# Weight-block sums of the q/v products on GpSimd, and a new order of the products around them

### Which function is being tuned?

```python
# x: (2, 8192, 1024) f32; INV_SQRT2 = 0.7071...
qkv = x @ W_qkv.T + b_qkv                     # q: columns 0..1023, v: columns 2048..3071
q, v = heads(qkv[..., :1024]), heads(qkv[..., 2048:])       # 16 heads of 64
cq, cv = haar_wavedec(q, 3), haar_wavedec(v, 3)             # Haar transform along the tokens
prod = [cq[j] * wq[j] * cv[j] * wv[j] for j in range(3)] + [cq[3] * cv[3]]
a = prod[0]
for d in prod[1:]:
    a = haar_idwt_step(a, d)
x = layernorm(x + a @ W_out.T + b_out)
wg, wu, wd = w_gate / 127, w_up / 127, w_down / 127         # integer weights, 3072 hidden
x = layernorm(x + (silu(x @ wg.T) * (x @ wu.T)) @ wd.T)
```

### What was edited?

All sixteen calls of `slab_sum` move from VectorE's list to GpSimd's, between its DMA issues for the bias additions, of which the last eight and the first gate/up weight load change places with them. On VectorE `x2_sum(0)` now forms the Q4 operand from tiles 8 to 11 inside the loop at c == 6, and the next two `x2_sum` calls stand in front of `qv_product(14)`; `stats(11)` stands right behind `y1_add(11)`, and `y1_add(12)` in front of `x_sum(0, 0)`. On TensorE M1 comes before M3 in groups 1 to 7. Two of the x temporaries swap places.

```diff
--- before.py
+++ after.py
@@ -45,14 +45,15 @@
     return (4 if t <= 7 else (0, 6, 2, 4, 6, 0, 2, 4)[t - 8]) + n
 
 
-GRP_ORDER = ("M5", "N2", "M3", "M1", "Q4", "M7", "N6")
+GRP_ORDER = ("M5", "N2", "M1", "M3", "Q4", "M7", "N6")
+GRP_ORDER0 = ("M5", "N2", "M3", "M1", "Q4", "M7", "N6")
 GRP_AB = (6, 2, 0)
 GRP_CD = (0, 6, 2)
-X2_ORDER = ("M3", "Q4", "M1", "M7", "N6")
+X2_ORDER = ("Q4", "M3", "M1", "M7", "N6")
 
 
 def _grp_done(c, name):
-    return 7 * c + GRP_ORDER.index(name) + 1
+    return 7 * c + (GRP_ORDER if c else GRP_ORDER0).index(name) + 1
 
 
 def _grp_bank(c, which):
@@ -155,7 +156,7 @@
     a1 = at16("t_a1", o_t + 512, 512).rearrange("p (t i) -> p t i", i=64)
     qb = at16("t_q", o_t + 4096, 4 * TG)
     pr = at16("t_p", o_t + 8192, 2 * 1024)
-    x2t = [at16(f"t_x2t{i}", o_x1T + (8192, 12288, 0)[i], 2048).rearrange("p (k t) -> p k t", t=TG) for i in range(3)]
+    x2t = [at16(f"t_x2t{i}", o_x1T + (0, 12288, 8192)[i], 2048).rearrange("p (k t) -> p k t", t=TG) for i in range(3)]
     w6 = [at16(f"t_w6{i}", o_x1T + 4096 + 1024 * i, 512) for i in range(2)]
     pa = at32("t_pa", o_x1T + 6144, TG)
     p5 = at32("t_p5", o_t + 1536, TG)
@@ -382,6 +383,19 @@
                 e.wait_ge(s_gu, _gu_done(j - 2, "N6u"))
             e.dma_start(out=w[:, 3072:4096], in_=wgu_d[j % NQ][:, 3072:4096]).then_inc(s_wgu[j % 2], 16)
 
+        def slab_sum(c, i):
+            for si in range(2):
+                e.wait_ge(s_slab[2 * c + si], 16)
+            w = slab[:, 2048 * c:2048 * (c + 1)].rearrange("p (b f) -> p b f", f=512)
+            if i == 0:
+                e.tensor_tensor(out=w2_sums(c), in0=w[:, 1:3], in1=w[:, 3:4].to_broadcast([128, 2, 512]),
+                                op=ALU.add).then_inc(s_ws, 1)
+            else:
+                e.wait_ge(s_ws, 2 * c + 1)
+                e.wait_ge(s_proj, 2 * BLOCKS.index((c, 1)) + 2)
+                e.tensor_tensor(out=w[:, 1:3], in0=w[:, 1:3], in1=w[:, 0:1].to_broadcast([128, 2, 512]),
+                                op=ALU.add).then_inc(s_ws, 1)
+
         def rstd_pool(L):
             e.wait_ge(s_ag, _ln_pos(L) + 1)
             e.tensor_scalar(out=rs[:, _ln(L):_ln(L) + 1], in0=mv[:, 2 * _ln(L) + 1:2 * _ln(L) + 2], scalar1=EPS,
@@ -411,11 +425,19 @@
             slab_load(c)
         for kk in range(NCH):
             wo_load(kk)
-        for t in range(10):
+        for t in range(8):
             bias_add(t)
+        for c in range(3):
+            slab_sum(c, 0)
+            slab_sum(c, 1)
+        for c in range(4, NCH):
+            bias_add(2 * c)
+            bias_add(2 * c + 1)
+            slab_sum(c - 1, 0)
+            slab_sum(c - 1, 1)
+        slab_sum(7, 0)
+        slab_sum(7, 1)
         wgu_load(0)
-        for t in range(10, NT):
-            bias_add(t)
         wgu_load(1)
         e.wait_ge(s_half, 1)
         rstd_pool(11)
@@ -525,13 +547,16 @@
             if c > 0:
                 wout_half(c - 1, 0)
                 wout_half(c - 1, 1)
-            e.wait_ge(s_x2, 1)
             e.wait_ge(s_g5, c + 1)
-            group_product(c, "M3")
-            e.wait_ge(s_x2, 3)
+            if c == 0:
+                e.wait_ge(s_x2, 2)
+                group_product(c, "M3")
+                e.wait_ge(s_x2, 3)
             e.wait_ge(s_w6, c + 1)
             e.wait_ge(s_gw, c + 1)
             group_product(c, "M1")
+            if c > 0:
+                group_product(c, "M3")
             group_product(c, "Q4")
             e.wait_ge(s_x2, 4)
             e.wait_ge(s_gz, c + 1)
@@ -1052,19 +1077,6 @@
             e.tensor_tensor(out=dst[:, :, 16:128], in0=vsrc[:, :, 16:128], in1=qsrc[:, :, 16:128],
                             op=ALU.mult).then_inc(s_pv, 1)
 
-        def slab_sum(c, i):
-            for si in range(2):
-                e.wait_ge(s_slab[2 * c + si], 16)
-            w = slab[:, 2048 * c:2048 * (c + 1)].rearrange("p (b f) -> p b f", f=512)
-            if i == 0:
-                e.tensor_tensor(out=w2_sums(c), in0=w[:, 1:3], in1=w[:, 3:4].to_broadcast([128, 2, 512]),
-                                op=ALU.add).then_inc(s_ws, 1)
-            else:
-                e.wait_ge(s_ws, 2 * c + 1)
-                e.wait_ge(s_proj, 2 * BLOCKS.index((c, 1)) + 2)
-                e.tensor_tensor(out=w[:, 1:3], in0=w[:, 1:3], in1=w[:, 0:1].to_broadcast([128, 2, 512]),
-                                op=ALU.add).then_inc(s_ws, 1)
-
         def slab_difference(c):
             if c == 0:
                 e.wait_ge(s_hm, 2 * NT)
@@ -1073,10 +1085,10 @@
             e.tensor_tensor(out=w6[c % 2], in0=w2_block(c, 0), in1=w2_block(c, 3), op=ALU.subtract).then_inc(s_w6, 1)
 
         def x2_sum(i):
-            e.wait_ge(s_hev, 2 * NT)
+            e.wait_ge(s_hev, 2 * (12 if i == 0 else NT))
             if i >= 3:
                 e.wait_ge(s_x2, i)
-            out, a, b = ((x2t[1], x2_block(0, 1), x2_block(1, 1)), (x2t[2], x2_block(1, 0), x2_block(0, 0)),
+            out, a, b = ((x2t[2], x2_block(1, 0), x2_block(0, 0)), (x2t[1], x2_block(0, 1), x2_block(1, 1)),
                          (x2t[0], x2_block(0, 0), x2_block(1, 1)), (x2_block(1, 0), x2_block(1, 0), x2_block(1, 1)),
                          (x2_block(0, 1), x2_block(0, 0), x2_block(0, 1)))[i]
             e.tensor_tensor(out=out, in0=a, in1=b, op=ALU.subtract if i < 2 else ALU.add).then_inc(s_x2, 1)
@@ -1344,32 +1356,20 @@
             for i in range(2):
                 if 3 <= c < 7:
                     cast(2 * c + 2 + i)
+                if c == 6 and i == 1:
+                    x2_sum(0)
                 qv_product(2 * c + i)
             inverse(c, 0)
-            if c == 2:
-                for i in range(2):
-                    slab_sum(0, i)
-            elif c == 3:
-                for i in range(4):
-                    slab_sum(1 + i // 2, i % 2)
-            else:
-                for i in range(2):
-                    slab_sum(c - 1, i)
-        x2_sum(0)
-        for i in range(2):
-            slab_sum(6, i)
+        x2_sum(1)
+        x2_sum(2)
         qv_product(14)
         slab_difference(0)
-        x2_sum(1)
-        x2_sum(2)
         qv_product(15)
         group_pre(0)
         x2_sum(3)
         x2_sum(4)
         inverse(7, 0)
         slab_difference(1)
-        for i in range(2):
-            slab_sum(7, i)
         group_final(0, 0)
         for c in range(1, NCH):
             group_final(c - 1, 1)
@@ -1401,15 +1401,15 @@
         y1_add(10)
         x1_norm(7)
         y1_add(11)
+        stats(11, s_y1)
+        y1_add(12)
         x_sum(0, 0)
-        y1_add(12)
         x_sum(0, 1)
         x_sum(0, 2)
         y1_add(13)
         x_sum(0, 3)
         x_sum(0, 4)
         y1_add(14)
-        stats(11, s_y1)
         y1_add(15)
 
         for hh in range(2):
```

### What did one profiled run look like?

How to read it: one execution, slowest core, us unless ns; L and a number is a source line. 1 busy time by engine, 2 the same in 40 slices (tenths; PEclk the granted TensorE clock), 3 DMA queues, 4 the chain that set the end, 5 groups by cost and what they waited for, 6 DMA issues and landing times.

```text
span 632.4 us, 10506 instructions; the slowest of 8 cores (629.8 to 632.4 us)
## 1 busy us (share of the span) xinstructions
PE 612.3 (97%) x2916; PEld 283.2 (45%) x2973; DVE 501.5 (79%) x796; ACT 298.4 (47%) x632; POOL 86.7 (14%) x131
## 2 busy tenths in 40 slices
PE   6999999999999999999999999999999999999995
PEld 3655534444444444444444444444444444444443
DVE  2368787677977889889999997888887777899954
ACT  2535537666874554555553111255455555521212
POOL 2651000400001111011001101221100100011101
PEclk9999999999999999999999999999999999999999
DMA  8999994491512933113107031413321221001211
GB/s 186 223 236 232 157 157 81 107 160 68 101 33 113 366 133 122 67 67 132 69 1 134 0 135 51 149 67 135 122 78 68 97 103 68 1 1 45 89 68 66
DMA packets 35241, 67.82 MB, mean 107 GB/s; under 512 B 19184, under 2 KB 19184, under 8 KB 34672
## 3 DMA queue, kind: packets, MB, share of 16 engines
q0 software_dynamic: 13248, 46.14, 29.1%
q1 hardware_dynamic: 21648, 20.98, 11.2%
q10 hardware_dynamic: 288, 0.03, 0.0%
HBM read 45.12 MB, written 8.39 MB: 85 GB/s over the span
## 4 chain that ended last, share of the span: by engine, by line
PE 90%; DMA 4%; DVE 3%; issue 2%; SPq 0%; ACT 0%; DVEq 0%; POOL 0%; ACTq 0%; POOLq 0%
PE pb L642 45%; PE pb L649 21%; PE pb L544 8%; PE pb L509 7%; PE pb L479 6%; DMA t_xr<-xn 3%; PE pb L499 1%; PE pb L465 1%; DMA t_w<-wgu 1%; DVE t_x2t L1082 0%; SPq L323 0%; DVE t_xr L1307 0%; DVE t_bst L1123 0%; DVE t_w L1160 0%; DVE t_w L1156 0%
## 5 line engine op out<-in xcount | busy, mean ns | idle before, releaser
L642 PE MATMUL pb<-t_x1T,t_w 128*128 128x512 bf16 x750 | 172.9, 379 | 1.7 <-DVE t_w L1160 0.7
L642 PEld LDWEIGHTS pb<-t_x1T,t_w 128*128 128x128 bf16 x768 | 74.8, 98 | 92.1 <-issue 3.0
L649 PE MATMUL pb<-t_wd,t_h 128*128 128x512 bf16 x376 | 84.9, 379 | 0.4
L928 ACT ACTIVATE t_sg<-pb 128x512 f32<-128x512 f32 x96 | 57.1, 595 | 29.5 <-DVE pb L1288 29.5
L642 PE MATMUL pb<-t_tx,t_w 128*128 128x512 bf16 x283 | 65.5, 379 | 1.6 <-DVE pb L1281 1.1
L642 PE MATMUL pb<-t_x1n,t_w 128*128 128x512 bf16 x283 | 65.6, 379 | 0.3
L649 PE MATMUL pb<-t_tf,t_hs 128*128 128x512 bf16 (+1 forms) x296 | 64.9, 370 | 0.3
L649 PEld LDWEIGHTS pb<-t_wd,t_h 128*128 128x128 bf16 x384 | 37.5, 98 | 45.3
L544 PE MATMUL pb<-t_wo,t_mix 128*128 128x512 bf16 x251 | 56.3, 379 | 0.3
L380 POOL DMA_DIRECT2D t_w<-wgu x24 | 13.5, 561 | 266.7 <-PE pb L642 173.7
L479 PE MATMUL pb<-t_xh,t_slab 128*128 128x512 bf16 x201 | 45.3, 379 | 0.4
(11 more groups left out here) (120 smaller groups left out, 841.7 us busy)
## 6 DMA issues: line engine op xcount, KB each, us to landing
t_w<-wgu POOLq DMA_DIRECT2D x24, 768.0 KB, 4.0
t_xr<-xn SPq DMA_DIRECT2D x16, 512.0 KB, 14.4
t_xr<-bout POOLq DMA_DIRECT2D x16, 512.0 KB, 46.4
y<-t_yb SPq DMA_DIRECT2D x15, 512.0 KB, 2.7
t_w<-wgu POOLq DMA_DIRECT2D x24, 256.0 KB, 3.0
t_wd<-wd POOLq DMA_DIRECT2D x4, 1536.0 KB, 8.8
t_slab<-wq POOLq DMA_DIRECT2D x8, 256.0 KB, 14.0
t_slab<-wv POOLq DMA_DIRECT2D x8, 256.0 KB, 16.4
```

Of the source, the lines that this page charges most:

```text
L642: mm = e.matmul(pb[bank], w[:, 128 * kk:128 * (kk + 1)], x[:, kk, :], start=(opens and kk == 0), stop=(kk == 3), skip_group_check=True)
L649: mm = e.matmul(out, left[:, c], right[:, c], start=(opens and c == 0), stop=(c == NK - 1), skip_group_check=True)
L928: e.activation(out=sg[i], in_=pb[bank], func=AF.Silu, bias=0.0, scale=S_DEQ).then_inc(s_silu, 1)
```

### How fast was the old version?

| what | value |
|---|---|
| time, median of 3 runs | 633.87 us (633.71 to 634.6) |
| the profiled execution | 633.94 us, span 632.4 us on the slowest core |
| PE (TensorE matmul) busy | 612.3 us (97%) |
| DVE (VectorE) busy | 501.5 us (79%) |
| ACT (ScalarE) busy | 298.4 us (47%) |
| POOL (GpSimd) busy | 86.7 us (14%) |
| granted TensorE clock, slowest core | 0.998 |
| the chain that ended last | PE 90%, DMA 4%, DVE 3%, issue 2% |
| GpSimd's own addition in this kernel, 128x512 f32 (L397, x16) | 1312 ns mean |
| the two slab_sum steps on VectorE, 128x1024 bf16 (L1060, L1065, x8 each) | 685 ns and 692 ns mean |
| VectorE busy from 70 to 90 us | 17.20 of 20 us |
| start of the first and the last matmul of the groups (L509) | 79.8 us and 155.3 us |

### What did the forecast say?

TensorE was taken to bound the kernel (612.3 of 632.4 us busy), so only its gaps could be won: 1.4 + 1.3 + 0.2 + 1.0 = 3.9 us. With perhaps a few tenths of contention, 630.2 us was forecast, range 629.2 to 632.2.

### Did it help?

Run time went up by 2.9%.

The changed kernel takes 652.47 us (median of 4, 652.01 to 653.08) against 634.02 us before; the ratio is 1.029, with a 95% interval of 1.0278 to 1.0302. It is 18.5 us slower, where 3.7 us less had been forecast.

A forecast was written before the change was run, and what follows sets the result against it.

The forecast's parts named there:

- sixteen weight sums would cost nothing on GpSimd: On GpSimd from 41 us on: 2.6 us each, 42 us for sixteen, finished near 85 us, needed by group 7 at 147 us.
- may cost a few tenths: Around group 0: some contention between GpSimd's and VectorE's accesses, not priced by the rows, might cost a few tenths of a us.
- The rival to the forecast: GpSimd needs 7.5 us per sum, the sixteenth ends at 161 us, group 7 stands 13 us: 643 us; chance of slower 0.04.
- Group 0: VectorE's subtraction for M1 comes at about 81.7 us, so M1 starts near 82.5 instead of 83.92: 1.4 us off.
- M7 behind M1: Groups 1 to 7: M1 a product earlier gives ScalarE's copy 0.86 us more; M7's wait of 0.18 us goes, 1.3 us together.
- Group 1: Ahead of group 1's M1, whose subtraction was late too: a further 0.2 to 0.3 us saved.
- The first gate/up M1: Start of the feed-forward part: its 1.06 us wait for VectorE's last addition, behind tile 11's statistics, shrinks by 1.0 us.

### Why was the prediction wrong?

The prediction was that sixteen weight sums would cost nothing on GpSimd, since that engine had room and their results are needed late, and that the time saved on VectorE and a better order would take 3.9 us of waits from TensorE; 630.2 us were forecast, 652.47 measured.

**The main cause.** While GpSimd adds two SBUF operands, a VectorE addition with both inputs in SBUF does not finish until GpSimd's ends, and TensorE waits for what stands behind it in VectorE's list. Twelve GpSimd additions whose output nothing reads, put into the kernel before with nothing else taken from VectorE, made it 651.85 us beside 634.56 on the same chip: 17.3 us from contention alone. The move of the sums alone gave 653.69 us (one execution), and the change without the move 633.18 us. In the changed kernel a 128x128 bf16 addition of the inverse transform, 0.22 us long before, took 1.06 to 1.29 us on average. The Trainium skill, in "SBUF — State Buffer", section "SBUF: two separate sides", says of the port pair that VectorE and GpSimd share that it is "an **exclusive lock**, not a bandwidth split": whichever starts first holds it for its whole instruction, a GpSimd one, or a VectorE one that runs in a 2-port performance mode or, against a GpSimd one that reads SBUF, has two SBUF inputs. The trace agrees: the VectorE addition that began at 43.25 us ended at 45.40, 0.08 us after GpSimd's, and the q/v product with one input in PSUM kept its 0.61 us.

**How 18.5 us come of it.** The six sums of chunks 0 to 2 run back to back from about 35 to 52 us, and beside them six of the inverse transform's additions last 1.3 to 4.2 us each, 14.3 us together, where such an addition took 0.2 to 0.4 us before. The q/v products stand behind these in VectorE's list, and TensorE, whose next block needs their PSUM bank, stood idle for 3.4 and 5.7 us, 9.1 in all. Just before group 0, beside the last four sums, four more additions last 1.7 to 2.4 us, and there TensorE waited 2.6 and 2.5 us, for an x sum and for the subtraction, where it had waited 1.3. These waits are 12.9 us more than before. The granted clock fell to 0.50, that is from 2.4 to 1.2 GHz, while TensorE stood idle for the 5.7 us, and again in the idle time at group 0. The 24 matmuls from 51.38 us on took 8.1 us and the 24 from 99.91 us on 7.8, where 24 at the full clock take 5.2: 5.5 us together. This core had started the blocks 1.4 us earlier than the one shown before, by its input loads. 12.9 + 5.5 - 1.4 = 17.0 us stand against 18.4 that are measured at the first matmul of the output projection (107.67 us against 89.27). Of the rest, 0.7 us is a wait for ScalarE's copy at 84.38 us that the kernel before does not have; the other 0.7 us was not traced.

**The step that failed** is the sentence that contention between the two engines "may cost a few tenths". It was named, not priced, and taken for a small slowdown; with the move of the sums alone it measured 19 us. GpSimd's busy share, 14%, said that the engine had room; it did not say that VectorE could work meanwhile. Before the change VectorE was busy for 12.3 of the 20 us from 30 to 50 us and for 17.2 of those from 70 to 90, and 39.0 us of GpSimd additions (21.6 + 17.4) had to go somewhere beside it.

The trace of the kernel before held the price already, in its feed-forward part, where GpSimd adds f32 tiles (L397) and VectorE bf16 ones (L1188). From a timeline, and the durations of all sixteen GpSimd additions (shortest, median, longest, in ns):

```profile
342.86 1.22 DVE L1188 TENSOR_TENSOR t_tf<-t_wd,t_tf 128x2048 bf16<-128x2048 bf16 x1
342.99 2.11 POOL L397 TENSOR_TENSOR t_yb<-t_yb,t_x1n 128x512 f32<-128x512 f32 x1 [32.43 <-ACT t_yb L947]
344.00 2.18 DVE L1188 TENSOR_TENSOR t_tf<-t_wd,t_tf 128x2048 bf16<-128x2048 bf16 x1
...
L397 POOL TENSOR_TENSOR t_yb<-t_yb,t_x1n x16: 1152/1157/2107, 343.0 to 621.6; 128x512 f32<-128x512 f32 x16
```

The first VectorE addition starts ahead of GpSimd's and keeps its 1.22 us, and GpSimd's takes 2.11 us in place of 1.16. The second starts while GpSimd's runs and takes 2.18 us in place of 1.22. TensorE did not wait for either. The mean of 1312 ns, from which the sums were estimated, is a mean over such held and free additions.

**The rival to the forecast** said slower for another reason: 7.5 us for each GpSimd sum, and a last group that waits for them. That was wrong too. The two kinds of sums took 2.2 and 2.7 us on average, much as the estimate of 2.6 from GpSimd's f32 addition had it, and the last one ended at 94.5 us, some 68 us before group 7's first product. The engine was as fast as forecast and the price was paid elsewhere.

**What was right.** With the sums back on VectorE and the rest kept, the parts can be read one by one.
- Group 0: forecast 1.4 us. From its first matmul to the output projection's first it took 8.38 us in place of 9.51, so 1.1 us, and that with sums still in VectorE's way.
- M7 behind M1: forecast 0.18 us in each group. Groups followed each other every 9.50 us in place of 9.67.
- Group 1: forecast 0.2 to 0.3 us saved. With the sums on VectorE its M1 waited 0.98 us, and from the output projection's first matmul to Q4 group 1 took 6.3 us in place of 5.5: 0.9 us lost. In the changed kernel M1 follows the output projection's matmuls without a wait.
- The first gate/up M1: forecast 1.0 us. It waits for nothing in either kernel with the new order; the stretch from the first product took 6.9 us in place of 8.1.
- Not forecast: at the start of the second half of the gate/up products TensorE waits for the weight sums behind a load, 0.5 to 1.4 us on the eight cores before, 1.6 to 2.2 in the changed kernel and 1.5 to 2.8 with the order alone, but 0.3 to 0.5 with the move alone. So the new order gives about 1 us back there. In the changed kernel the granted clock was 0.75 and 0.82 in the eight microseconds behind that wait, at most another 1.7 us. Why the load comes later after its request was not settled.

The order by itself brought 634.56 to 633.18 us (0.9983, 0.9973 to 0.9994). Its parts, read on single cores, come to 1.1 + 1.2 + 1.2 us won and 0.9 + about 1.1 us lost. So the reordering was worth 1.4 us and not 3.9: besides the contention, the loss in group 1 and the wait further on were missing from the sum.

### What carries over to other kernels?

An engine's idle share is room only if its work can run beside the others'. Before two-input work is moved from VectorE to GpSimd, look at what VectorE does in that stretch: if it adds SBUF tiles and stands near TensorE's path, the moved work is put in front of it, here at 39 us for 11 us saved. Reorderings whose waits can be read in the trace are better tried by themselves, and a stretch of idle TensorE must be priced with the clock that follows it, here 5.5 us on 12.9. And where the two engines already meet somewhere in the kernel before, the longest and the shortest duration of one form tell what a mean hides.

### What did the runs show of the hardware?

- VectorE and GpSimd shut each other out by whole instructions, and only for some forms. Shut out: bf16 `tensor_tensor` and `scalar_tensor_tensor` with both inputs in SBUF (128x512: 0.42 and 0.69 us alone, over 2 us beside a GpSimd addition). The number of inputs is not all of it: a `tensor_scalar` of the second layer norm, 128x1024 f32 with one SBUF tile as input, took 0.81 us by itself and 1.65 us where it met a GpSimd addition, in the kernel before as in the changed one. Not shut out: a product with one input in PSUM (0.61 us throughout). The statistics of the layer norm read one SBUF input and were not held up either; in the feed-forward part of the changed kernel they start beside a GpSimd addition that has 0.33 us to go. The two cases with one SBUF input, the first from the kernel before (durations in ns: shortest, median, longest), the second from the changed one:

```profile
L1139 DVE TENSOR_SCALAR t_yb<-t_yb,t_mv,t_rs x16: 544/808/1647, 361.6 to 628.8; 128x1024 f32<-128x1024 f32 x14, 128x512 f32<-128x512 f32 x2
...
418.57 1.15 POOL L411 TENSOR_TENSOR t_yb<-t_yb,t_x1n 128x512 f32<-128x512 f32 x1 [1.84 <-ACT t_yb L972]
...
419.39 0.69 DVE L1135 BATCH_NORM_STATS2 t_bst<-t_yb 128x6 f32<-128x512 f32 x1
```

- The time for which an instruction is shut out counts as busy in the profile, not as idle: VectorE's busy time rose by 18.4 us (501.5 to 519.9) while sixteen instructions of together 11.0 us left it. A mean that grows for an unchanged instruction is the sign to look for.
- A 128x1024 bf16 addition took 2.12 us on GpSimd at the shortest, against 0.69 on VectorE.
- GpSimd's recorded spans are not sharp. Its first sum is shown from 35.64 us for 5.28 us, while a VectorE addition was already held from 33.67 to 37.84, and three more VectorE additions run at their usual 0.29 to 0.42 us inside that span; which engine held the other in which part can't be read there. The Trainium skill, in "Perfetto Trace Analysis", section "GPSIMD Engine Instruction", calls such spans unreliable for timing, and here they bear that out.
